# Graph attention on one Trainium2 core: the value products of a group in one block of 96 matmuls instead of three blocks of 32

## The chip, the cores and the metric

The kernel runs on one core of a Trainium2 chip. The metric is the device time of one launch in microseconds, the median over several runs. Engines are named as the profile names them: PE (TensorE matmul) with PEld (its weight loads), DVE (VectorE), ACT (ScalarE), POOL (GpSimd) and SP (SyncE, which issues the DMAs).

## What is computed

```python
# x: 64 graphs x 128 nodes x 384, adj: 64 x 128 x 128; 12 heads of 32
q = (x @ Wq.T).reshape(B, N, 12, 32)
k = (x @ Wk.T).reshape(B, N, 12, 32)
v = (x @ Wv.T + bv).reshape(B, N, 12, 32)
a = jnp.einsum('bnhd,bmhd->bhnm', q, k) * SCALE + adj[:, None]
a = softmax(where(all(a == 0, -1), -inf, a)); a = nan_to_num(a)
o = jnp.einsum('bhnm,bmhd->bnhd', a, v).reshape(B, N, 384)
out = layernorm(x + o @ Wo.T + bo)          # no scale and shift
```

## The kernel before

**Tiling.** Four graphs are a group (GB = 4), so there are 16 groups; four heads are a chunk (HC = 4), so a group has three chunks; one graph in one chunk is a unit, 12 to a group. Projections are split into a high and a low part in fp32r and take nine matmuls each: three parts by three blocks of the 384 inputs. Scores, transposes and value products are fp32, and each takes two instruction records in the scores and value products: 32 records for the scores of a chunk (16 products with 32 rows of weights, four heads side by side) and 32 for the values of a chunk (16 products with 32 columns of weights).

**Stages of a group g.** `project_qk(g, i)` (L644), i = 0 to 5, gives keys and queries of the three chunks in turn, and ACT copies each out of PSUM (`copy_qk`, L320). `scores(g, c)` (L680) fills the four banks `ps_scores`. DVE turns them into negated logits with the adjacency added and takes the row maxima (`minus_logits`, L415, sixteen per chunk), ACT takes the exponentials with their sums (`exp_unit`, L310), DVE forms the row scales (L429, L436), POOL multiplies (`scale`, L258). `transposes(g, c)` (L689) writes the transposed probabilities into the same `ps_scores` banks, and ACT copies them to `probs_T` (`copy_probs_T`, L326; for group 0 DVE does it, `first_probs_T`, L467). `project_v` (L654) makes the values, which DVE copies with the bias (`v_copy`, L454). `values(g, c)` (L701) multiplies values and `probs_T` into the one bank `ps_oT`; ACT rounds that to `oT_hi` (`round_oT`, L333) and DVE takes the rest as `oT_lo` (`low_oT`, L445). `project_out` (L664) makes the output of one graph, and DVE adds the residual (`residual`, L475) and normalises.

**PSUM.** Of eight banks four are `ps_scores`, one is `ps_oT`, three are `ps_proj`, which projections share by the tables `QK_BANK`, `V_BANK`, `OUT_BANK`.

**Order.** Every engine has its own program, written out by hand, with semaphores between them. One body per group has three steps s = 0, 1, 2; bodies 2 to 14 run in a loop, the others are written out for the start and the end (`prev` false means that there is no group before, `nxt` false that none follows). What PE does in a body with both neighbours:

| step | PE, in this order |
|---|---|
| 0 | values(g-1, 1); scores(g, 0); keys and queries 2, 3; transposes(g-1, 2); keys and queries 4, 5 |
| 1 | values(g-1, 2); scores(g, 1); project_v 0, 1, 2; transposes(g, 0); project_v 3; project_out(g-1, 0) |
| 2 | values(g, 0); scores(g, 2); project_out(g-1, 1 to 3); transposes(g, 1); keys and queries 0, 1 of g+1 |

Ahead of the transposes PE waits for all logits of the step's scores, since both use `ps_scores`. `scores(g, c)` waits for the ACT copies of its keys and queries (`qk_copied`). On ACT a step runs: `round_oT`, two `exp_unit`, four `copy_probs_T`, two `exp_unit`, with the copies of keys and queries between the units of step 0 and behind the two last units of step 2 (in step 2 `round_oT` stands ahead of `copy_probs_T`). On DVE steps 0 and 1 begin with `low_oT`, then the sixteen `minus_logits`; in step 2 one `residual` stands ahead of them, and `low_oT(g, 0)` comes later. The last group (body 15 from step 2, and the end) has an order of its own.

Of the kernel before, what the change touches and what calls it, by code (L numbers as in the profile page):

```python
# [14 lines left out]
GB = 4  # L15


def graph_attention(nc, x, xT, adj, wqT, wkT, wvT, woT, bv, bo, out):
# [9 lines left out]
    SCALE = float(HID) ** -0.5  # L28
    A_RING, E_RING, PT_RING = 4, 12, 4
    WARM_UP = 10  # L30
# [3 lines left out]
    with ctx:  # L34
# [55 lines left out]
        QK_BANK = (0, 1, 0, 1, 2, 0)  # L90
        V_BANK = (1, 2, 0, 1)
        OUT_BANK = (2, 0, 1, 2)
# [59 lines left out]
        def oT_slot(g, c):  # L152

            return NC + c if c < 2 and known(g, GROUPS - 1) else c

        def bodies(engine, body):
# [138 lines left out]
        def _(act):  # L295
# [26 lines left out]
            def copy_probs_T(g, u):  # L322
                act.wait_ge(transposed, at(g, UNITS, u))
                if u % GB == 0:
                    act.wait_ge(values_done, at(g, STEPS, u // GB - 1))
                nc.scalar.copy(probs_T[:, u % PT_RING].rearrange("p h n -> p (h n)"), ps_scores[u % GB][:]) \  # L326
                    .then_inc(probs_T_done, 1)

            def round_oT(g, c, first):
                act.wait_ge(values_done, at(g, STEPS, c))  # L330
                if c == 0 and not first and not known(g, GROUPS - 1):
                    act.wait_ge(out_product, at(g - 1, GB, GB - 1))
                nc.scalar.copy(oT_hi[:, oT_slot(g, c)], ps_oT[:]).then_inc(oT_hi_done, 1)  # L333

            def body(g, prev2, prev, cur, nxt):
                if not cur and nxt:
                    copy_qk(0, 0)
                    copy_qk(0, 1)
                    round_weight("v")
                    round_weight("o")  # L340
                for s in range(STEPS):
                    w = chunk_of(g, s - 2, prev, cur)
                    if w and s < 2:
                        round_oT(*w, first=False)
                    if cur:
                        exp_unit(g, GB * s, prev)
                        if s == 0:
                            copy_qk(g, 2)
                        exp_unit(g, GB * s + 1, prev)
                        if s == 0:  # L350
                            copy_qk(g, 3)
                    if w and s == 2:
                        round_oT(*w, first=not prev)
                    if (t := chunk_of(g, s - 1, prev, cur)) and (prev or not cur):
                        for j in range(GB):
                            copy_probs_T(t[0], GB * t[1] + j)
                    if cur:
                        exp_unit(g, GB * s + 2, prev)
                        if s == 0:
                            copy_qk(g, 4)  # L360
                        if s == 2 and nxt:
                            copy_qk(g + 1, 0)
                        exp_unit(g, GB * s + 3, prev)
                        if s == 0:
                            copy_qk(g, 5)
                        if s == 2 and nxt:
                            copy_qk(g + 1, 1)
# [4 lines left out]
        def _(dve):  # L372
# [70 lines left out]
            def low_oT(g, c):  # L443
                dve.wait_ge(oT_hi_done, at(g, STEPS, c))
                nc.vector.tensor_tensor(oT_lo[:, oT_slot(g, c)], ps_oT[:], oT_hi[:, oT_slot(g, c)].bitcast(F32), ALU.subtract) \  # L445
                    .then_inc(oT_lo_done, 1)
# [16 lines left out]
            def first_probs_T(u):  # L463
                dve.wait_ge(transposed, at(0, UNITS, u))
                if u == GB:
                    dve.wait_ge(values_done, at(0, STEPS, 0))
                nc.vector.tensor_copy(probs_T[:, u % PT_RING].rearrange("p h n -> p (h n)"), ps_scores[u % GB][:]) \  # L467
                    .then_inc(probs_T_done, 1)
# [78 lines left out]
            def body(g, prev2, prev, cur, nxt):  # L547
# [3 lines left out]
                for s in range(STEPS):  # L551
                    if cur and not nxt and s == 2:
                        last_third_step(g)
                        continue
                    w = chunk_of(g, s - 2, prev, cur)
                    if w and s < 2:
                        low_oT(*w)
                    if cur:
# [21 lines left out]
                    if cur:  # L580
                        absolute_max(g, GB * s + 1)
                        scale_of_rows(g, GB * s + 1)
                    if w and s == 2:
                        low_oT(*w)
                    if prev and cur and s == 2:
# [30 lines left out]
        def _(pe):  # L616
# [52 lines left out]
            def scores(g, c, prev):  # L669
                pe.wait_ge(qk_copied, at(g, 2 * NC, 2 * c + 1))  # L670
                if known(g, GROUPS - 1) and c == 2:

                    pe.wait_ge(probs_T_done, at(g, UNITS, GB - 1))
                if c or prev:
                    pe.wait_ge(logits_done, at(g, UNITS, GB * c - 1))
                for b in range(GB):
                    nodes = slice(b * N, (b + 1) * N)
                    for h in range(HC):
                        head = slice(h * HD, (h + 1) * HD)
                        last = pe.matmul(ps_scores[h][:, nodes], q_sb[head, c, nodes], k_sb[head, c, nodes],  # L680
                                         start=True, stop=True)
                last.then_inc(scores_done, 1)
# [9 lines left out]
            def values(g, c, very_first):  # L692
                pe.wait_ge(probs_T_done, at(g, UNITS, GB * c + GB - 1))
                if c == 0:
                    pe.wait_ge(v_done, at(g, GB, GB - 1))
                if not very_first:
                    pe.wait_ge(oT_lo_done, at(g, STEPS, c - 1))
                for b in range(GB):
                    for h in range(HC):
                        ch = (c * HC + h) * HD  # L700
                        last = pe.matmul(ps_oT[h * HD:(h + 1) * HD, b * N:(b + 1) * N], v[:, b, ch:ch + HD],  # L701
                                         probs_T[:, b, h], start=True, stop=True)
                last.then_inc(values_done, 1)

            def first_half(g, s, prev2, prev, outs=(1, 2, 3)):
# [10 lines left out]
                if s == 1:  # L716
                    if not prev:
                        pe.wait_ge(w_lo_done["v"], 1)
                    for b in range(3):
                        pe.wait_ge(qk_copied, at(g, 2 * NC, 3 + b))  # L720
                        project_v(g, b)
                if s == 2 and prev:
                    for b in outs:
                        pe.wait_ge(*((v_done, at(g, GB, b + 1)) if b < 3 else (y_done, at(g - 1, GB, 0))))
                        if b == 0:
# [3 lines left out]
                if s == 2 and not prev:  # L729

                    for i in range(2):
                        pe.wait_ge(v_done, at(g, GB, 2 + i))
                        project_qk(g + 1, i, passes=(0, 1))

            def second_half(g, s, prev2, prev, nxt):
# [5 lines left out]
                if s == 1:  # L741
                    pe.wait_ge(v_done, at(g, GB, 0))
                    project_v(g, 3)
                    if prev and nxt:
                        pe.wait_ge(v_done, at(g, GB, 1))
                        pe.wait_ge(w_lo_done["o"], 1)
# [16 lines left out]
            def body(g, prev2, prev, cur, nxt):  # L763
# [15 lines left out]
                for s in range(STEPS):  # L779
                    if not nxt and s == 2:  # L780
# [8 lines left out]
                        return  # L789
                    if w := chunk_of(g, s - 2, prev, cur):  # L790
                        values(*w, very_first=w[0] is g and not prev and w[1] == 0)
                    scores(g, s, prev)
# [38 lines left out]
```

## Time and profile before

| | us |
|---|---|
| median of 3 runs (lowest, highest) | 625.04 (624.89, 626.09) |
| profiled execution, its own time | 625.7 |
| its span, from the first to the last instruction | 623.9 |

The mean granted TensorE clock of the profiled execution is 0.991 of full speed. In the rows of a timeline the first number is the start in us from the beginning of the span and the second the length; rows of the same kind are merged and carry their count.

### The profile page before, as it was taken

Reading aid. Unit: us, or ns where it says so; the run is one execution under the profiler, and the core shown is the slowest. Engines: PE = TensorE matmul, PEld = TensorE weight load, DVE = VectorE, ACT = ScalarE, POOL = GpSimd, SP = SyncE. Lnnn points to the kernel's source line nnn. Section 1 sums busy time; section 2 is a strip of 40 time slices with the busy share of each in tenths; the row PEclk is TensorE's granted clock in tenths of the full one; section 3 lists DMA queues with packets and bytes.
Section 4 is the critical chain, followed back from the end, with each engine's and each line's share of the span. In section 5 each row is a group of like instructions: output and inputs, shape, how many; then the busy total and the mean of one; then the engine's idle time right before and its main releaser. Section 6 shows DMA issues by size and latency. Waiting matters only on the chain.

```text
span 623.9 us, 19025 instructions
## 1 busy us (share of the span) xinstructions
PE 605.3 (97%) x5856; PEld 532.4 (85%) x5856; DVE 561.4 (90%) x2562; ACT 469.7 (75%) x1869; POOL 372.3 (60%) x392
## 2 busy tenths in 40 slices
PE   6978999999999999999999999999999999999995
PEld 4867989889898897989889898897989889898894
DVE  5887899989999999899999999999899999999986
ACT  3848688777877878688777877878688777877891
POOL 2567474675737566574675837566574675837751
PEclk9979999999999999999999999999999999999998
DMA  8210031220313103031220313103031220313102
GB/s 288 76 47 23 3 119 54 87 83 0 118 50 118 50 5 129 34 118 50 86 82 0 118 50 118 50 8 130 30 118 50 93 75 0 118 50 102 52 2 101
DMA packets 30694, 44.97 MB, mean 72 GB/s; under 512 B 1232, under 2 KB 28368, under 8 KB 30672
## 3 DMA queue, kind: packets, MB, share of 16 engines
q1 hardware_dynamic: 30672, 44.70, 20.7%
q8 instruction: 11, 0.18, 0.1%
q14 instruction: 11, 0.09, 0.0%
HBM read 32.11 MB, written 12.58 MB: 72 GB/s over the span
## 4 chain that ended last, share of the span: by engine, by line
PE 91%; DVE 3%; ACT 1%; DMA 1%; SPq 1%; issue 1%; POOLq 0%; POOL 0%; DVEq 0%
PE ps_proj L644 30%; PE ps_proj L664 16%; PE ps_proj L654 16%; PE ps_scores L689 13%; PE ps_scores L680 8%; PE ps_oT L701 8%; DMA wo_raw<-in_woT 1%; DVE neg_logits L415 1%; ACT probs L310 1%; DVE probs_T L467 1%; DVE abs_max L423 0%; SPq L181 0%; DVE v L454 0%; SPq L192 0%; SPq L186 0%
## 5 line engine op out<-in xcount | busy, mean ns | idle before, releaser
L310 ACT ACTIVATE probs<-neg_logits,neg_max 128x128 f32<-128x128 f32 x768 | 300.1, 403 | 105.9 <-DVE neg_max L415 105.9
L258 POOL TENSOR_TENSOR probs<-probs,row_scale 128x512 f32<-128x512 f32 x192 | 204.1, 1066 | 227.0 <-DVE row_scale L436 226.4
L415 DVE CUSTOM_DVE_ANT_0 neg_logits<-ps_scores,neg_adj 128x128 f32<-128x128 f32 x768 | 165.7, 285 | 4.2 <-PE ps_scores L680 3.9
L310 ACT ACTIVATION_READ_ACCUMULATOR probs<-neg_logits,neg_max 128x1 f32 x768 | 153.6, 200 | 0.0
L423 DVE TENSOR_REDUCE abs_max<-neg_logits 128x4 f32<-128x512 f32 x192 | 125.9, 676 | 0.0
L326 ACT COPY probs_T<-ps_scores 128x512 f32<-128x512 f32 x184 | 94.3, 601 | 15.5 <-PE ps_scores L689 15.4
L689 PE MATMUL ps_scores<-ident,probs 128*128 128x128 f32 x768 | 91.6, 272 | 0.0
L689 PEld LDWEIGHTS ps_scores<-ident,probs 128*128 128x128 f32 x768 | 86.6, 141 | 3.5 <-DVE neg_max L415 0.2
L664 PE MATMUL ps_proj<-wo_hi,oT_hi 128*128 128x384 f32 x189 | 65.9, 349 | 0.0
L664 PE MATMUL ps_proj<-wo_hi,oT_lo 128*128 128x384 f32 x189 | 64.0, 338 | 0.0
L664 PE MATMUL ps_proj<-wo_lo,oT_hi 128*128 128x384 f32 x189 | 63.9, 338 | 0.0
L415 DVE DVE_READ_ACCUMULATOR2_ANT neg_max<- 128x1 f32 x768 | 63.5, 83 | 0.0
L248 POOL TENSOR_TENSOR x_rows<-x_rows,bo_rows 128x384 f32<-128x384 f32 x60 | 58.8, 1012 | 0.0
L680 PE MATMUL ps_scores<-k_sb,q_sb 32*128 32x128 f32 x1536 | 57.2, 286 | 0.7 <-ACT q_sb L320 0.7
L701 PE MATMUL ps_oT<-probs_T,v 128*32 128x128 f32 x1536 | 52.7, 279 | 4.9 <-DVE v L454 3.3
L680 PEld LDWEIGHTS ps_scores<-k_sb,q_sb 32*128 32x128 f32 x1536 | 48.0, 189 | 10.8 <-issue 9.7
L272 POOL TENSOR_TENSOR xT_lo<-xT_raw,xT_hi 128x512 fp32r<-128x512 f32 x45 | 57.2, 1303 | 0.0
L701 PEld LDWEIGHTS ps_oT<-probs_T,v 128*32 128x32 f32 x1536 | 39.7, 111 | 20.4 <-issue 18.2
L445 DVE TENSOR_TENSOR oT_lo<-ps_oT,oT_hi 128x512 fp32r<-128x512 f32 x48 | 33.0, 688 | 23.1 <-ACT oT_hi L333 23.1
L436 DVE SCALAR_TENSOR_TENSOR row_scale<-abs_max,inv_sum 128x4 f32<-128x4 f32 x192 | 45.4, 236 | 6.3
L654 PE MATMUL ps_proj<-wv_hi,xT_hi 128*128 128x384 f32 x192 | 46.8, 352 | 0.0
L496 DVE TENSOR_SCALAR y<-y,mean_var,inv_std 128x384 f32<-128x384 f32 x60 | 46.0, 826 | 0.0
(70 smaller groups left out, 1048.0 us busy)
## 6 DMA issues: line engine op xcount, KB each, us to landing
xT_raw<-in_xT SPq DMA_DIRECT2D x15, 768.0 KB, 5.6
x_rows<-in_x SPq DMA_DIRECT2D x15, 768.0 KB, 4.5
out<-y SPq DMA_DIRECT2D x15, 768.0 KB, 3.6
adj_raw<-in_adj SPq DMA_DIRECT2D x16, 256.0 KB, 3.7
xT_raw<-in_xT SPq DMA_DIRECT2D x3, 256.0 KB, 4.4
x_last<-in_x SPq DMA_DIRECT2D x1, 768.0 KB, 6.0
out<-y_last SPq DMA_DIRECT2D x4, 192.0 KB, 2.0
wv_raw<-in_wvT SPq DMA_DIRECT2D x1, 576.0 KB, 7.3
```

Of the source, the lines that this page charges most:

```text
L248: nc.gpsimd.tensor_tensor(x_rows[:, b], x_rows[:, b], bo_rows[:], ALU.add).then_inc(bo_added, 1)
L258: nc.gpsimd.tensor_tensor(e, e, row_scale[:, u % E_RING].unsqueeze(2).to_broadcast([P, HC, N]), ALU.mult).then_inc(probs_scaled, 1)
L310: last = nc.scalar.activation(probs[:, r, h], neg_logits[:, u % A_RING, h], ACT.Exp, scale=-1.0, bias=neg_max[:, r, h:h + 1], accum_out=ex ...
L326: nc.scalar.copy(probs_T[:, u % PT_RING].rearrange("p h n -> p (h n)"), ps_scores[u % GB][:]) \
L415: last = nc.vector.tensor_tensor_reduce(out=neg_logits[:, u % A_RING, h], in0=ps_scores[h][:, b * N:(b + 1) * N], in1=neg_adj[:, b], scale ...
L423: nc.vector.tensor_reduce(abs_max[:, u % E_RING], neg_logits[:, u % A_RING], AX_X, ALU.max, apply_absolute_value=True).then_inc(abs_done, 1)
L644: last = pe.matmul(ps_proj[QK_BANK[i]][:], parts[n][0][:, kc, cols], parts[n][1][:, kc], start=(n == 0 and kc == 0), stop=(n == 2 and kc = ...
L654: last = pe.matmul(ps_proj[V_BANK[b]][:, 0:HID], x_part[:, kc, nodes], w_part[:, kc], start=(n == 0 and kc == 0), stop=(n == 2 and kc == N ...
L664: last = pe.matmul(bank[:, 0:HID], o_part[:, oT_slot(g, kc), nodes], w_part[:, kc], start=(kc == 0 and n == 0), stop=(kc == NC - 1 and n = ...
L680: last = pe.matmul(ps_scores[h][:, nodes], q_sb[head, c, nodes], k_sb[head, c, nodes], start=True, stop=True)
L689: last = pe.transpose(ps_scores[b][:, h * N:(h + 1) * N], probs[:, u % E_RING, h], ident[:])
L701: last = pe.matmul(ps_oT[h * HD:(h + 1) * HD, b * N:(b + 1) * N], v[:, b, ch:ch + HD], probs_T[:, b, h], start=True, stop=True)
```

## The change

Values of group g-1 leave step 2 of body g-1 and step 0 of body g; all three chunks are made in step 1 of body g, ahead of `scores(g, 1)`: 96 records in a row, chunk 0 into `ps_oT`, chunk 1 into `ps_proj[1]`, chunk 2 into `ps_proj[2]`. ACT and DVE do their three `round_oT` and three `low_oT` at the head of step 1. `probs_T` has twelve places instead of four. `scores` waits by itself for the `probs_T` copies that free its banks, which the wait of `values` did before. `V_BANK` is turned so that the second and third graphs' values follow into the banks that `low_oT` frees. Group 15 keeps its order at the end.

```diff
-    A_RING, E_RING, PT_RING = 4, 12, 4
+    A_RING, E_RING, PT_RING = 4, 12, 12
-        V_BANK = (1, 2, 0, 1)
+        V_BANK = (0, 1, 2, 0)
+        def oT_bank(g, c):
+            return ps_oT if c == 0 or known(g, GROUPS - 1) else ps_proj[c]
 ...
 # ACT, copy_probs_T
                 if u % GB == 0:
-                    act.wait_ge(values_done, at(g, STEPS, u // GB - 1))
+                    act.wait_ge(values_done, at(g - 1, STEPS, u // GB))
 # ACT, body
                 for s in range(STEPS):
-                    w = chunk_of(g, s - 2, prev, cur)
-                    if w and s < 2:
-                        round_oT(*w, first=False)
+                    if prev and cur and s == 1:
+                        for c in range(NC):
+                            round_oT(g - 1, c, first=not prev2)
 ...
-                    if w and s == 2:
-                        round_oT(*w, first=not prev)
+                    if cur and not nxt and s == 2:
+                        round_oT(g, 0, first=False)
 # DVE, first_probs_T
-                if u == GB:
-                    dve.wait_ge(values_done, at(0, STEPS, 0))
 # DVE, body
-                    w = chunk_of(g, s - 2, prev, cur)
-                    if w and s < 2:
-                        low_oT(*w)
+                    if prev and cur and s == 1:
+                        for c in range(NC):
+                            low_oT(g - 1, c)
 ...
-                    if w and s == 2:
-                        low_oT(*w)
 # PE, scores
-                if known(g, GROUPS - 1) and c == 2:
-                    pe.wait_ge(probs_T_done, at(g, UNITS, GB - 1))
+                if c > 1 or prev:
+                    pe.wait_ge(probs_T_done, at(g, UNITS, GB * (c - 1) - 1))
 # PE, values
-                if not very_first:
+                if not very_first and (c == 0 or known(g, GROUPS - 1)):
                     pe.wait_ge(oT_lo_done, at(g, STEPS, c - 1))
+                if c and not known(g, GROUPS - 1):
+                    pe.wait_ge(qk_copied, at(g + 1, 2 * NC, 2 + c))
 ...
-                        last = pe.matmul(ps_oT[h * HD:(h + 1) * HD, b * N:(b + 1) * N], v[:, b, ch:ch + HD],
-                                         probs_T[:, b, h], start=True, stop=True)
+                        last = pe.matmul(oT_bank(g, c)[h * HD:(h + 1) * HD, b * N:(b + 1) * N], v[:, b, ch:ch + HD],
+                                         probs_T[:, GB * c + b, h], start=True, stop=True)
 # PE, first_half, step 1 (project_v 0 to 2)
-                        pe.wait_ge(qk_copied, at(g, 2 * NC, 3 + b))
+                        if b == 0:
+                            pe.wait_ge(qk_copied, at(g, 2 * NC, 5))
+                        elif prev:
+                            pe.wait_ge(oT_lo_done, at(g - 1, STEPS, b))
+                        else:
+                            pe.wait_ge(qk_copied, at(g, 2 * NC, 2 + b))
 # PE, body
-                    if w := chunk_of(g, s - 2, prev, cur):
-                        values(*w, very_first=w[0] is g and not prev and w[1] == 0)
+                    if prev and s == 1:
+                        for c in range(STEPS):
+                            values(g - 1, c, very_first=not prev2)
                     scores(g, s, prev)
```

The waits for `v_done` ahead of `project_out` and of the next group's keys and queries follow the turned `V_BANK`.

## Rows read from the trace of the kernel before

**Rows 1.** The page's busy times of the engines.
```profile
PE 605.3 (97%) x5856; PEld 532.4 (85%) x5856; DVE 561.4 (90%) x2562; ACT 469.7 (75%) x1869; POOL 372.3 (60%) x392
```

**Rows 2.** Busy times and clock of a window one period long (stretch, length, engines, PEclk).
```profile
273.37:310.77 37.40, 37.40 (x367) 33.05 (x367) 34.56 (x160) 29.30 (x118) 23.06 (x24) 1.00 0.20 68
```

**Rows 3.** Timeline of PE, one group in the loop (start, length, what).
```profile
285.04 0.86 PE L644 MATMUL ps_proj<-xT_lo,wq_hi 128*128 128x512 f32 x3
285.83 1.08 PE L701 MATMUL ps_oT<-probs_T,v 128*32 128x128 f32 x32
286.85 1.17 PE L680 MATMUL ps_scores<-k_sb,q_sb 32*128 32x128 f32 x32
287.95 0.79 PE L654 MATMUL ps_proj<-wv_hi,xT_hi 128*128 128x384 f32 x3
...
292.74 1.91 PE L689 MATMUL ps_scores<-ident,probs 128*128 128x128 f32 x16
...
298.76 1.17 PE L680 MATMUL ps_scores<-k_sb,q_sb 32*128 32x128 f32 x32
...
304.74 1.91 PE L689 MATMUL ps_scores<-ident,probs 128*128 128x128 f32 x16
...
309.99 0.85 PE L644 MATMUL ps_proj<-xT_lo,wq_hi 128*128 128x512 f32 x3
310.77 1.08 PE L701 MATMUL ps_oT<-probs_T,v 128*32 128x128 f32 x32
```

**Rows 4.** Timeline of PE, the first 52 us.
```profile
11.78 0.84 PE L644 MATMUL ps_proj<-xT_lo,wq_hi 128*128 128x512 f32 x3
13.29 1.17 PE L680 MATMUL ps_scores<-k_sb,q_sb 32*128 32x128 f32 x32 [0.68 <-ACT q_sb L320]
...
22.92 0.86 PE L644 MATMUL ps_proj<-xT_lo,wq_hi 128*128 128x512 f32 x3
23.71 1.17 PE L680 MATMUL ps_scores<-k_sb,q_sb 32*128 32x128 f32 x32
...
36.42 1.93 PE L701 MATMUL ps_oT<-probs_T,v 128*32 128x128 f32 x32 [3.31 <-DVE v L454]
...
44.08 1.91 PE L689 MATMUL ps_scores<-ident,probs 128*128 128x128 f32 x16
...
49.98 1.17 PE L680 MATMUL ps_scores<-k_sb,q_sb 32*128 32x128 f32 x32
```

**Rows 5.** Timeline of ACT, the same group as rows 3.
```profile
286.98 0.59 ACT L333 CAST oT_hi<-ps_oT 128x512 fp32r<-128x512 f32 x1
...
310.90 0.59 ACT L320 COPY q_sb<-ps_proj 128x512 f32<-128x512 f32 x1
```

**Rows 6.** Timeline of DVE, the same group.
```profile
287.60 0.69 DVE L445 TENSOR_TENSOR oT_lo<-ps_oT,oT_hi 128x512 fp32r<-128x512 f32 x1 [0.81 <-ACT oT_hi L333]
...
299.51 0.16 DVE L436 SCALAR_TENSOR_TENSOR row_scale<-abs_max,inv_sum 128x4 f32<-128x4 f32 x1
300.26 0.56 DVE L475 TENSOR_TENSOR y<-ps_proj,x_rows 128x384 f32<-128x384 f32 x1 [0.58 <-PE ps_scores L680]
...
304.11 0.08 DVE L415 DVE_READ_ACCUMULATOR2_ANT neg_max<- 128x1 f32 x1
```

**Rows 7.** Timeline of DVE, group 0.
```profile
32.15 2.47 DVE L467 COPY probs_T<-ps_scores 128x512 f32<-128x512 f32 x4
...
36.47 1.94 DVE L461 CAST xT_hi<-xT_raw 128x512 fp32r<-128x512 f32 x3
...
40.44 0.29 DVE L415 CUSTOM_DVE_ANT_0 neg_logits<-ps_scores,neg_adj 128x128 f32<-128x128 f32 x1 [1.75 <-PE ps_scores L680]
...
43.83 0.08 DVE L415 DVE_READ_ACCUMULATOR2_ANT neg_max<- 128x1 f32 x1
```

**Rows 8.** PE in two windows of the start (stretch, length, PE busy, PEclk, DMA).
```profile
12.00:24.00 12.00, 10.83 (x79) 1.00 0.56 207
36.00:40.00 4.00, 3.58 (x64) 0.50 0.01 4
```

More of the change, by code:

```diff
@@ L332, in round_oT @@
                     act.wait_ge(out_product, at(g - 1, GB, GB - 1))
-                nc.scalar.copy(oT_hi[:, oT_slot(g, c)], ps_oT[:]).then_inc(oT_hi_done, 1)
+                nc.scalar.copy(oT_hi[:, oT_slot(g, c)], oT_bank(g, c)[:]).then_inc(oT_hi_done, 1)
             def body(g, prev2, prev, cur, nxt):
@@ L341, in body @@
                 for s in range(STEPS):
-                    w = chunk_of(g, s - 2, prev, cur)
-                    if w and s < 2:
-                        round_oT(*w, first=False)
+                    if prev and cur and s == 1:
+                        for c in range(NC):
+                            round_oT(g - 1, c, first=not prev2)
+                    if prev and not cur and s < 2:
+                        round_oT(g - 1, s + 1, first=False)
                     if cur:
@@ L444, in low_oT @@
                 dve.wait_ge(oT_hi_done, at(g, STEPS, c))
-                nc.vector.tensor_tensor(oT_lo[:, oT_slot(g, c)], ps_oT[:], oT_hi[:, oT_slot(g, c)].bitcast(F32), ALU.subtract) \
+                nc.vector.tensor_tensor(oT_lo[:, oT_slot(g, c)], oT_bank(g, c)[:], oT_hi[:, oT_slot(g, c)].bitcast(F32),
+                                        ALU.subtract) \
                     .then_inc(oT_lo_done, 1)
@@ L723, in first_half @@
                     for b in outs:
-                        pe.wait_ge(*((v_done, at(g, GB, b + 1)) if b < 3 else (y_done, at(g - 1, GB, 0))))
+                        pe.wait_ge(*((v_done, at(g, GB, 3 if b else 2)) if b < 3 else (y_done, at(g - 1, GB, 0))))
                         if b == 0:
@@ L731, in first_half @@
                     for i in range(2):
-                        pe.wait_ge(v_done, at(g, GB, 2 + i))
+                        pe.wait_ge(v_done, at(g, GB, GB - 1))
                         project_qk(g + 1, i, passes=(0, 1))
@@ L744, in second_half @@
                     if prev and nxt:
-                        pe.wait_ge(v_done, at(g, GB, 1))
+                        pe.wait_ge(v_done, at(g, GB, 2))
                         pe.wait_ge(w_lo_done["o"], 1)
```

## The prediction, made before the changed kernel was run

> **What bounds the kernel now.** I read the page first: PE is busy 97% of the span, DVE 90%, ACT 75% [rows 1]. To see whether that 97% is a real bound I took the busy times of one period in the loop: PE is busy for all of its 37.40 us at the full clock, while DVE, ACT and POOL each have time left [rows 2]. So in the loop every microsecond added to PE's queue, or spent waiting in it, is a microsecond of the kernel, 14 times over from the first scores of group 1 (49.98 [rows 4]) to the first scores of group 15. Then I read PE's timeline for the order and the price of each block [rows 3], its timeline in the first 52 us, where the same blocks stand without a neighbour [rows 4], and the timelines of ACT and DVE for when they reach the copies and the logits [rows 5 to 7].
>
> **The value products.** A block of 32 costs 1.01 to 1.02 us from its start to that of the scores behind it (285.83 to 286.85). Scores that follow a projection directly start 0.79 us after the last three matmuls of the projection do (22.92 to 23.71 [rows 4]), and values that follow one also 0.79 (285.04 to 285.83 [rows 3]). So going in costs the same for either, and a values block taken out of steps 0 and 2 gives back its whole 1.01 us. Inside a block, 32 records span 1.08 us, of which the last one is about 0.27 long (an estimate, from the mean of the records), so each starts 0.81/31 = 0.026 us after the one before. A block of 96 then costs 1.01 + 64 x 0.026 = 2.67 us. Per group: three blocks out, -3.03; one in, +2.67; sum -0.36 us. What is saved are two ends of a block, 0.18 us each. No row shows the two places inside the new block where bank and semaphore change. Their bounds are nothing and the price of a block's end, 0.18 each, so the saving lies between 0.36 and 0 per group. I take 0.36, since PE passes from one projection to the next over a wait without a gap: all nine-matmul groups stand in an unbroken period [rows 2].
>
> **What stood under the moved block.** In step 0 of before, values(g-1, 1) lie between the projection of query 0 of the group and scores(g, 0), which read the ACT copy of that very query. That copy can't start before the projection ends: it begins at 310.90 and ends at 311.49 [rows 5], while PE works on values from 310.77 to 311.78 [rows 3]. The copy is hidden by the block, and the change takes the block away. The same pair stands bare once in this trace, in the first group: the last three matmuls of the projection start at 11.78 and the scores at 13.29, 1.51 us later instead of 0.79, with ACT's copy as the releaser [rows 4]. That is a stall of 0.72 us with an ACT that waits ready. In the loop ACT comes from its last exponential and starts the copy at 310.90; its end at 311.49, plus 0.04 for the signal (an estimate of mine, between nothing and a tenth), puts the scores at 311.53, against 310.77 without a wait: 0.76 us. ACT is not earlier in the changed kernel: its four copies of transposes in step 2 wait for PE's transposes either way, and everything behind them follows at the same distance. So +0.76 per group (0.72 to 0.80). DVE's logits, the exponentials and the transposes of the step are queued behind these scores; they shift with them, and PE with all of them.
>
> **Step 2, where DVE gets less room.** From transposes(g, 0) at 292.74 to scores(g, 2) at 298.76 PE takes 6.02 us, with 1.01 of values in it; after the change 5.01. DVE's chain in that stretch hangs on the transposes (ACT copies them, then exponentials, then sums) and ends at 299.67, which is 6.93 behind the transposes [rows 6]. Before, DVE then waits 0.58 for the scores and begins the residual at 300.26, 7.52 behind. Scores 1.01 earlier allow 6.51; DVE comes at 6.97. Its logits are complete 3.93 us later (300.26 to 304.19), at 10.90. PE wants its transposes at 12.00 - 1.01 = 10.99. In group 0, where PE waited for just this, they started 0.18 after the last logits (43.90 to 44.08 [rows 4, 7]). So PE waits 10.90 + 0.18 - 10.99 = 0.09 us; bounds nothing and 0.28 (if it needs the 0.37 that stand between both in step 0). +0.09.
>
> **Step 1, the new drain.** Chunk 2 ends 2.67 us after the block starts. ACT's rounding takes 0.59 and DVE's subtraction about 0.65 [rows 5, 6], so the last `low_oT` is done some 4.0 us in. DVE can take the logits of scores(g, 1) from about 4.1 in (2.67 plus the 1.43 that it needed behind the start of the scores at 286.85), sixteen at 0.21 each end at 7.5, and PE's transposes come at 2.67 + 1.10 + 4.79 = 8.56. `project_v` 1 and 2 need their banks at about 5.3 and 6.9. Cost nothing, covered by 1.0 us of projection; with a drain later than that each tenth is 0.1 per group.
> The Trainium skill (TensorEngine Tiling, PSUM Bottleneck) says that packing small matmuls speeds up TensorE but not the emptying of PSUM, so that the copies may become the bottleneck. By that rule the block of 96 would wait for its copies; it is the fourth case below.
>
> Twelve places in `probs_T` and other semaphores on ACT cost nothing: those waits ask for values long done. `project_v` 0 now waits for the copy of query 2, which ends at 286.98 [rows 5], 2.9 us before it is needed in the longer block.
>
> **The loop** then gains or loses -0.36 + 0.76 + 0.09 = +0.49 us a period, 14 x 0.49 = +6.9.
>
> **The start.** Group 0 has no values in step 2 any more. PE had waited 3.31 us for them, until v of the last graph was copied, and its clock was then at half: values took 1.93 instead of 1.08 [rows 4, 8]. Now scores(0, 2) wait only for the transposes' copies, done at 34.62, and DVE finds them ready when it comes from rounding the next input (38.41, plus two small operations): it starts at 38.7 instead of 40.44 [rows 7]. That is 1.75 us; on top the values of group 0, 1.01, no longer stand ahead of scores(1, 0) at 49.98. Together -2.8. Bounds: -1.0 if the clock falls again and its late rise eats the rest, -3.4 if DVE's spared subtraction (0.6) counts too.
>
> **The end.** Body 15 still makes values(14, all) in step 1: 2.67 instead of 1.01, +1.66. Its step 2 is as before.
>
> **Sum.** 6.9 - 2.8 + 1.7 = +5.8 us on a span of 623.9. The profiled execution was 625.7, so 631.5; the median of the runs, 625.04, lies 0.7 under it: 630.8.
>
> **Rivals.**
> 1. My case, the copy of query 0 comes bare and costs more than the block saves: 630.8. Chance 0.55.
> 2. The same, but the changes of bank and semaphore inside the block cost as much as two ends (0.36): 15 x 0.36 = 5.4 more, 636.2. For it: no row shows such a change between matmuls that follow at 26 ns. Against: the projections pass theirs unseen. 0.17.
> 3. The other side: the stall is not seen or made good, as by slack which I take for none. Without it the sum is 5.8 - 14 x 0.76 = -4.8, 620.2, faster. It decides when the stall is below 0.76 - 5.8/14 = 0.35 us. Against it: the bare pair of the first group, and a PE that has no idle time to give. 0.08.
> 4. DVE becomes late, in step 1 behind three subtractions or in step 2 by all its 0.46: 14 x (0.46 - 0.09) = 5.2 more, 636.0. For it: DVE is busy 34.56 of 37.40 and I find 0.1 to spare in two steps. 0.13.
> 5. The clock. After the 3.31 us of waiting PE ran at 0.50 of its 2.4 GHz; behind the short stalls of the first 24 us, 0.68 us the longest there, it kept 1.00 [rows 8]. If a stall of 0.76 brought it down in every period, at the price seen behind 36.42 (values 0.85 and scores as much again), the kernel would lose 14 x 1.7 = 24, 655. 0.03. The Trainium skill (TensorE: Matmul & The Clock Gate, A second HAM failure mode) describes such micro-idles between groups of matmuls pulling the clock down; the first 24 us speak against it here.
> 6. The change makes no difference, as the parts cancel: 625.0. 0.04.
>
> **Range.** Case 1 alone: stall 0.72 to 0.80, step 2 from 0 to 0.28, start from -3.4 to -1.0, taken together 627.5 to 634.5. With cases 2 and 4 the upper end goes to 637; 3, 5 and 6 stay out. A measurement here can tell 0.2% (1.25 us) from no change: faster 0.08, same 0.05, slower 0.87.
>
> **What would show it.** PE's timeline in the loop: one row of 96 value records 2.67 us ahead of scores (a larger number: case 2). Ahead of scores(g, 0) an idle stretch of about 0.7 us released by ACT's `q_sb`, 14 to 15 times, near 10.6 us in the table of waits; if it is missing, case 3. A period of 37.9 instead of 37.40. Ahead of the transposes of step 2 a small wait on DVE's `neg_max`; if it is 0.4, or stands in step 1, case 4. Scores(1, 0) near 47.2. PEclk at 1.00 behind each stall. I would be wrong above all if the engines' order at the seam of two groups differs from what I read, or PE's queue of 96 short matmuls runs dry for a reason that blocks of 32 do not show.

## The result, and the profile after

The changed kernel is slower: 639.6 us (638.42 to 640.08, 4 runs) against 625.57 us (624.89 to 626.36, 4 runs), a ratio of 1.0222 with a 95% interval of 1.0209 to 1.0234. That is 14.0 us where 5.8 were forecast; 639.6 lies above the range of 627 to 637. The profiled execution took 638.42 us, the shortest of the four, and its span is 636.5, 12.6 more than that of before. All rows of after in this section are of that execution.

The page's busy times of the changed kernel:

```profile
PE 603.5 (95%) x5856; PEld 532.2 (84%) x5856; DVE 563.1 (88%) x2562; ACT 472.1 (74%) x1869; POOL 371.8 (58%) x392
```

PE is busy for 1.8 us less than in [rows 1] and the span is 12.6 longer, so it is idle for 14.4 us more. The question is where it stands idle. The busy times of one period in the loop (stretch, length, then PE, PEld, DVE, ACT and POOL with their instructions, clock, DMA share, GB/s):

```profile
290.14:328.38 38.24, 37.33 (x368) 33.05 (x367) 34.64 (x160) 29.47 (x118) 23.03 (x24) 1.00 0.20 69
```

A period is 38.24 us against 37.40 in [rows 2]; PE is idle for 0.91 of it where it had not been idle at all, still at the full clock. The table of waits (engine, line, what released it: us in total, times, longest):

```profile
PE ps_scores L684 <- ACT q_sb L324: 14.5, 16, 2.0
...
DVE y L481 <- issue: 2.5, 13, 0.2
```

The first row is the forecast stall on the copied query, 16 times (two of them in the start: the 0.68 of the first group, which the kernel before has too, and one of 2.0). The second is one that the forecast did not have: thirteen times, as often as the loop runs, DVE stands 0.2 us ahead of the residual, and nothing that the profile shows released it. PE's timeline of one group in the loop shows where both are felt:

```profile
290.14 1.08 PE L708 MATMUL ps_oT<-probs_T,v 128*32 128x128 f32 x32
291.04 1.93 PE L708 MATMUL ps_proj<-probs_T,v 128*32 128x128 f32 x64
292.89 1.17 PE L684 MATMUL ps_scores<-k_sb,q_sb 32*128 32x128 f32 x32
...
298.79 1.91 PE L693 MATMUL ps_scores<-ident,probs 128*128 128x128 f32 x16
...
303.80 1.17 PE L684 MATMUL ps_scores<-k_sb,q_sb 32*128 32x128 f32 x32
...
309.90 1.96 PE L693 MATMUL ps_scores<-ident,probs 128*128 128x128 f32 x16
311.62 0.94 PE L648 MATMUL ps_proj<-xT_hi,wk_hi 128*128 128x512 f32 x3
...
315.19 0.86 PE L648 MATMUL ps_proj<-xT_lo,wq_hi 128*128 128x512 f32 x3
316.92 1.17 PE L684 MATMUL ps_scores<-k_sb,q_sb 32*128 32x128 f32 x32 [0.86 <-ACT q_sb L324]
```

Read it against [rows 3], from the bottom up:
- **The seam of two groups.** Scores(g, 0) follow the projection by 1.73 us (315.19 to 316.92). Without a wait it is 0.79, so the stall is 0.94, where 0.76 was forecast.
- **Step 2.** From scores to transposes 6.10 us (303.80 to 309.90), and 1.72 for the transposes. Before it was 5.98 (298.76 to 304.74) and 1.66 (304.74 to 306.40, the row below). So +0.18, where +0.09 was forecast.
- **Step 1.** Scores to transposes take 5.90 us (292.89 to 298.79): no wait behind the triple drain.
- **The block of 96** costs 2.75 (290.14 to 292.89) where 2.67 was forecast: its first 32 take 0.90 instead of 0.83 until the second bank begins, the other 64 take 1.85. So the three blocks become cheaper by 0.28 a group, not by 0.36.

The row of the kernel before that follows the transposes of step 2:

```profile
306.40 0.95 PE L644 MATMUL ps_proj<-xT_hi,wk_hi 128*128 128x512 f32 x3
```

The same two places outside the loop, where the bodies are written out (group 1 and the first scores of the loop's first body, then group 15):

```profile
74.67 1.17 PE L684 MATMUL ps_scores<-k_sb,q_sb 32*128 32x128 f32 x32
80.57 1.91 PE L693 MATMUL ps_scores<-ident,probs 128*128 128x128 f32 x16
82.23 0.93 PE L648 MATMUL ps_proj<-xT_hi,wk_hi 128*128 128x512 f32 x3
...
85.80 0.87 PE L648 MATMUL ps_proj<-xT_lo,wq_hi 128*128 128x512 f32 x3
87.53 1.17 PE L684 MATMUL ps_scores<-k_sb,q_sb 32*128 32x128 f32 x32 [0.87 <-ACT q_sb L324]
...
582.87 0.86 PE L648 MATMUL ps_proj<-xT_lo,wq_hi 128*128 128x512 f32 x3
584.40 1.17 PE L684 MATMUL ps_scores<-k_sb,q_sb 32*128 32x128 f32 x32 [0.68 <-ACT q_sb L324]
```

Group 15's scores come 1.53 us behind the projection, a stall of 0.74, close to the 0.76 forecast. Step 2 of body 1 takes 5.90 and 1.66 (74.67, 80.57, 82.23), without a wait. In the loop both are worse by 0.2, and 87.53 is so already (1.73) although no branch back has been taken before it. What differs inside the loop is that a wait's threshold is worked out from the loop's register and is no constant. ACT and DVE at those two places of the loop (the copy of query 0 on ACT, then the end of DVE's stretch of step 2):

```profile
316.11 0.57 ACT L324 COPY q_sb<-ps_proj 128x512 f32<-128x512 f32 x1
```

```profile
305.49 0.16 DVE L443 SCALAR_TENSOR_TENSOR row_scale<-abs_max,inv_sum 128x4 f32<-128x4 f32 x1
305.84 0.56 DVE L481 TENSOR_TENSOR y<-ps_proj,x_rows 128x384 f32<-128x384 f32 x1 [0.19 <-issue]
```

The copy ends at 316.68 and PE starts 0.24 later; I had taken 0.04 for the signal. The residual starts 0.35 behind the row scale; in [rows 6] the scores were awaited there, for 0.58, which would hide such a thing.

**The start.** PE's timeline (the first values projection, transposes and scores of group 0, keys of group 1, transposes, scores(1, 0)), and its clock in one window:

```profile
25.57 0.77 PE L658 MATMUL ps_proj<-wv_hi,xT_hi 128*128 128x384 f32 x3 [0.53 <-ACT q_sb L324]
...
30.36 1.91 PE L693 MATMUL ps_scores<-ident,probs 128*128 128x128 f32 x16
...
34.89 1.17 PE L684 MATMUL ps_scores<-k_sb,q_sb 32*128 32x128 f32 x32 [1.05 <-issue]
38.72 1.62 PE L648 MATMUL ps_proj<-xT_hi,wk_hi 128*128 128x512 f32 x3 [2.66 <-DVE xT_hi L469]
...
43.98 2.19 PE L693 MATMUL ps_scores<-ident,probs 128*128 128x128 f32 x16
...
49.56 1.17 PE L684 MATMUL ps_scores<-k_sb,q_sb 32*128 32x128 f32 x32 [1.98 <-ACT q_sb L324]
```

```profile
38.00:42.00 4.00, 3.28 (x8) 0.50 0.01 4
```

The wait for the last values is gone, but the next thing that PE needs, the rounded input of group 1, comes 2.66 us late, and behind 1.05 and 2.66 us of waiting the granted clock is 0.50 again. Keys and queries take 5.26 us (38.72 to 43.98), the transposes come late, and scores(1, 0) start at 49.56, not near 47.2: 0.42 us earlier than in [rows 4], where 2.8 were forecast.

The first row shows a wait that the kernel before does not have. With the turned `V_BANK` the first values projection needs the bank of query 2, and in group 0 no value block stands ahead of it. It starts 1.70 us behind scores(0, 1) (23.87) instead of 1.11 (23.71 to 24.82), which makes 0.6 later. The first transposes start at 30.36 against 29.62; from there to scores(1, 0) it is 19.20 us against 20.36, so 1.16 are gained there.

The whole of the 12.6 us of span, part by part:

| part | before | after | difference | forecast |
|---|---|---|---|---|
| up to scores(1, 0) | 49.98 | 49.56 | -0.42 | -2.8 |
| from there to scores(15, 0), 14 periods | 523.60 | 534.84 | +11.24 | +6.9 |
| from there to the end | 50.32 | 52.10 | +1.78 | +1.7 |

### The profile page after: what moved, and what is told of

Same layout as the page of the kernel before. It is cut to its first block, busy times and chain, and to the rows that moved or that the text cites. A ratio compares the mean times of both kernels' runs of the same rounds, so it can differ in the third digit from the quotient of the medians.

```text
span 636.5 us, 19050 instructions
## 1 busy us (share of the span) xinstructions
PE 603.5 (95%) x5856; PEld 532.2 (84%) x5856; DVE 563.1 (88%) x2562; ACT 472.1 (74%) x1869; POOL 371.8 (58%) x392
## 4 chain that ended last, share of the span: by engine, by line
PE 78%; ACT 14%; issue 3%; DVE 2%; DMA 1%; SPq 1%; ACTq 0%; POOLq 0%; POOL 0%; DVEq 0%
PE ps_proj L648 21%; PE ps_proj L668 16%; PE ps_proj L658 15%; PE ps_scores L693 11%; ACT probs L314 8%; PE ps_scores L684 8%; PE ps_proj L708 4%; ACT probs_T L331 4%; PE ps_oT L708 3%; DMA wo_raw<-in_woT 1%; ACT q_sb L324 1%; DVE neg_logits L422 1%; DVE probs_T L473 0%; SPq L185 0%; ACT k_sb L324 0%
## 5 line engine op out<-in xcount | busy, mean ns | idle before, releaser
L314 ACT ACTIVATION_READ_ACCUMULATOR probs<-neg_logits,neg_max 128x1 f32 x768 | 151.0, 197 | 0.0
L331 ACT COPY probs_T<-ps_scores 128x512 f32<-128x512 f32 x184 | 94.1, 596 | 16.3 <-PE ps_scores L693 14.4
L648 PE MATMUL ps_proj<-xT_hi,wk_hi 128*128 128x512 f32 x141 | 45.3, 430 | 3.9 <-DVE xT_hi L469 2.7
L658 PE MATMUL ps_proj<-wv_hi,xT_lo 128*128 128x384 f32 x192 | 43.8, 337 | 0.0
L658 PE MATMUL ps_proj<-wv_lo,xT_hi 128*128 128x384 f32 x192 | 43.8, 337 | 0.0
```

What stands on the lines that cost most here:

```text
L314: last = nc.scalar.activation(probs[:, r, h], neg_logits[:, u % A_RING, h], ACT.Exp, scale=-1.0, bias=neg_max[:, r, h:h + 1], accum_out=ex ...
L648: last = pe.matmul(ps_proj[QK_BANK[i]][:], parts[n][0][:, kc, cols], parts[n][1][:, kc], start=(n == 0 and kc == 0), stop=(n == 2 and kc = ...
L658: last = pe.matmul(ps_proj[V_BANK[b]][:, 0:HID], x_part[:, kc, nodes], w_part[:, kc], start=(n == 0 and kc == 0), stop=(n == 2 and kc == N ...
```

## The experiments

The theory that came out of the two traces has three parts: the bare query copy (S, some 0.75 a period); waits with a register threshold that come to light where a queue has run empty (some 0.19 at the seam and 0.27 in step 2, in the 13 bodies of the loop); and a fall of the clock at the start. The rivals: the branch of the loop itself, a block of 96 that is slow for a reason of its own, and a clock loss that follows the stalls everywhere. Each kernel was timed beside the kernel before on the same chip.

**1 and 2. The loop written out**, in the kernel after (a1) and, as a control, in the kernel before (b1).

```diff
-            with engine.Fori(2, GROUPS - 1) as g:
+            for g in range(2, GROUPS - 1):
```

> The changed kernel with bodies 2 to 14 written out instead of looped; nothing else differs. In the trace of the changed kernel the loop costs 38.24 us a period, 0.35 more than forecast, while the bodies outside the loop show what was forecast: the stall ahead of scores(15, 0) is 0.74 us beyond a gap without a wait instead of 0.94, and body 1 has no wait ahead of the transposes of step 2 (5.90 us from scores to transposes instead of 6.10, and 1.66 instead of 1.72 us for the transposes). Theory L (a blocking wait whose threshold comes from the loop's register, with more such waits behind it, costs 0.2 to 0.3 us of queue time once no queued work covers it): the stall falls to 0.74 and the wait ahead of the transposes goes, the period falls to 37.8, 13 periods give 5.5 us less, about 634 us. Rival A (the 0.2 us belong to the state of the engines in mid-kernel, ACT and DVE later than in the first and the last bodies): period stays at 38.2 and the time at 639 to 640.

> Control: the kernel before with the same bodies written out. Theory L: PE's queue is never empty in that loop (period 37.40 with PE busy throughout, the same in body 1), so the register waits are covered and the time stays within 0.2% of 625.5. If unrolling gives a gain in itself (loop branch, instruction loading), this one falls by as much as the changed kernel does, 5 us.

Measured: a1 633.45 us (632.92 to 633.99), before 625.48, ratio 1.0123 (1.0101 to 1.0145); b1 625.35, ratio 1.0000 (0.9989 to 1.0011). PE's timeline of a1, the same stretch:

```profile
302.55 1.17 PE L684 MATMUL ps_scores<-k_sb,q_sb 32*128 32x128 f32 x32
...
308.44 1.91 PE L693 MATMUL ps_scores<-ident,probs 128*128 128x128 f32 x16
310.11 0.95 PE L648 MATMUL ps_proj<-xT_hi,wk_hi 128*128 128x512 f32 x3
...
313.69 0.86 PE L648 MATMUL ps_proj<-xT_lo,wq_hi 128*128 128x512 f32 x3
315.22 1.17 PE L684 MATMUL ps_scores<-k_sb,q_sb 32*128 32x128 f32 x32 [0.68 <-ACT q_sb L324]
```

and of DVE in a1's step 2:

```profile
304.14 0.16 DVE L443 SCALAR_TENSOR_TENSOR row_scale<-abs_max,inv_sum 128x4 f32<-128x4 f32 x1
304.32 0.56 DVE L481 TENSOR_TENSOR y<-ps_proj,x_rows 128x384 f32<-128x384 f32 x1
```

The stall at the seam is 0.74 (1.53 less 0.79), step 2 takes 5.89 and 1.67, and DVE starts the residual 0.18 behind the row scale instead of 0.35. A period is 37.78 instead of 38.24; 13 x 0.46 = 6.0, and 639.6 - 633.45 is 6.15. Before, where PE never ran empty in the loop, writing it out is worth nothing. So 6 of the 14 us exist only in a loop, and only in the changed kernel.

**3. Which part of the loop: the branch or the waits.** a2 keeps the loop and turns the order of the three waits ahead of the scores, so that the one that blocks stands last.

```diff
             def scores(g, c, prev):
-                pe.wait_ge(qk_copied, at(g, 2 * NC, 2 * c + 1))
                 if c > 1 or prev:
                     pe.wait_ge(probs_T_done, at(g, UNITS, GB * (c - 1) - 1))
                 if c or prev:
                     pe.wait_ge(logits_done, at(g, UNITS, GB * c - 1))
+                pe.wait_ge(qk_copied, at(g, 2 * NC, 2 * c + 1))
```

> The changed kernel with the waits of scores in another order: the one that blocks (copy of the query) last, those for the copied transposes and the logits, long fulfilled, ahead of it. Theory L: what stands behind the blocking wait is worked off before it, so the scores start about 0.05 instead of 0.24 us behind the end of ACT's copy, stall 0.94 to about 0.75 to 0.85, 13 times: 1 to 2.5 us less, 637 to 638.5. Rival A, or a theory in which only the loop's branch at the seam costs: no change, 639.6.

Measured: 636.86 us (636.34 to 637.08), ratio 1.0179 (1.0156 to 1.0201). PE at the seam of a2, then ACT's copy:

```profile
315.01 0.86 PE L648 MATMUL ps_proj<-xT_lo,wq_hi 128*128 128x512 f32 x3
316.55 1.17 PE L684 MATMUL ps_scores<-k_sb,q_sb 32*128 32x128 f32 x32 [0.68 <-ACT q_sb L324]
```

```profile
315.92 0.57 ACT L324 COPY q_sb<-ps_proj 128x512 f32<-128x512 f32 x1
```

The projection to the scores is 1.54, the stall 0.75: the 0.19 are gone with the loop and its branch still there. The copy ends at 316.49 and the scores start 0.06 later, where it was 0.24; in a1, with the waits in their old order but constant thresholds, it is 0.06 too (315.16 to 315.22). 13 x 0.19 = 2.5, and 639.6 - 636.86 is 2.7. They were the two waits behind the blocking one, which PE works off only when it is released. The other 3.4 of the 6 us come with step 2: a1 takes 0.26 less than after there (7.56 instead of 7.82 from the scores to what follows the transposes), 13 times. a2 leaves step 2 as it is (6.10 us from scores to transposes).

The Trainium skill (Runtime: NRT & Kernel Launch, Instruction fetch mechanics) says that a taken branch breaks the sequential prefetch of instructions, and names this as a reason why kernels prefer full unrolling. No run here shows such a cost: b1 is not faster than before, but there a queue that is ahead could hide it, as it hides the waits. In the changed kernel the 0.19 go with the branch in place, and the lateness of step 2 arises in the middle of a body.

**4. The block of chunk 0 put back between projection and scores** (a3): values(g-1, 0) in step 0, chunks 1 and 2 as a block of 64 in step 1, still none in step 2.

```diff
-                    if prev and s == 1:
-                        for c in range(STEPS):
+                    if prev and s < 2:
+                        for c in ((0,), (1, 2))[s]:
                             values(g - 1, c, very_first=not prev2)
```

and so for `round_oT` on ACT and `low_oT` on DVE.

> One part of the change undone: values of chunk 0 (32 records) with their rounding and subtraction stand at the head of step 0 ahead of scores(g, 0) again, chunks 1 and 2 (64 records) in step 1; step 2 has none, as in the changed kernel. Theory S (the copy of query 0 is bare because the value block left): the stall of 0.94 goes, one end of a block comes back (0.1 to 0.18), the period is 38.24 - 0.94 + 0.15 = 37.45 and the time about 639.6 - 15 x 0.79 = 628; what remains over before is the wait ahead of the transposes of step 2, 0.2 to 0.27. Rival B (the long run of short matmuls or the triple drain is what costs): the period stays above 37.9, time above 634.

Measured: 625.2 us (624.76 to 626.09), ratio 0.9999 (0.9989 to 1.0008), a period of 37.44. PE in a3, from step 2 across the seam:

```profile
296.53 1.17 PE L684 MATMUL ps_scores<-k_sb,q_sb 32*128 32x128 f32 x32
...
302.64 1.96 PE L693 MATMUL ps_scores<-ident,probs 128*128 128x128 f32 x16
...
307.94 0.86 PE L648 MATMUL ps_proj<-xT_lo,wq_hi 128*128 128x512 f32 x3
308.73 1.08 PE L708 MATMUL ps_oT<-probs_T,v 128*32 128x128 f32 x32
309.74 1.17 PE L684 MATMUL ps_scores<-k_sb,q_sb 32*128 32x128 f32 x32
```

The stall is gone and nearly the whole loss with it. Step 2 still takes 6.11. The time came out some 3 us under what was expected. 1.6 of them are the start of the profiled execution (scores(1, 0) at 48.00 instead of 49.56), and that is luck in the main: a6 below, the same program up to there, has them at 49.34, with the clock low for longer. Another 0.7 are that the median of the kernel after lies 1.2 above its profiled execution and that of a3 0.4.

**5. The control to that** (a8): the same blocks of 32 and 64 as in a3, but chunk 0 in step 2, where the kernel before had it, and nothing between projection and scores.

```diff
+                    if s == 2:
+                        values(g, 0, very_first=not prev)
                     if prev and s == 1:
-                        for c in range(STEPS):
+                        for c in (1, 2):
                             values(g - 1, c, very_first=not prev2)
```

and so for `round_oT` on ACT and `low_oT` on DVE.

> The mirror of the variant with chunk 0 back in step 0: chunk 0 is back in step 2 instead (values(g, 0) ahead of scores(g, 2), its rounding and subtraction where they were in the kernel before), chunks 1 and 2 stay in step 1, step 0 has none. As many blocks and records as in that variant (period 37.44, time 625.2). Theory S (what counts is whether anything stands between the projection of query 0 and scores(g, 0)): the stall of 0.94 stays, the wait of the transposes of step 2 goes (DVE has its 1.01 us again), the period is 37.26 + 0.94 = 38.2, time 638 to 640. Rival B (the block of 96 or the triple drain is what costs): a block of 64 as in the variant, so the period falls to 37.5 and the time to about 626.

Measured: 638.0 us (636.78 to 639.1), before 625.75, ratio 1.0192 (1.0175 to 1.0209), a period of 38.21. PE in a8:

```profile
305.69 1.17 PE L686 MATMUL ps_scores<-k_sb,q_sb 32*128 32x128 f32 x32
...
311.66 1.91 PE L695 MATMUL ps_scores<-ident,probs 128*128 128x128 f32 x16
...
316.91 0.85 PE L650 MATMUL ps_proj<-xT_lo,wq_hi 128*128 128x512 f32 x3
318.66 1.17 PE L686 MATMUL ps_scores<-k_sb,q_sb 32*128 32x128 f32 x32 [0.90 <-ACT q_sb L324]
```

Block sizes are equal in a3 and a8 and the times are 12.8 us apart; what decides is whether a block covers the copy of the query. With a block in step 2 again, DVE waits for the scores as before and step 2 takes 5.97: PE is not held there. What is lost is the stall of 0.96 (1.75 less 0.79) less the 0.14 that the block of 64 saves (1.88 instead of twice 1.01): 0.82, and the period is 0.81 longer than before's.

**6. The stall filled** (a9): five unread matmuls, 0.8 us of PE work into a bank that is free, between the projection of query 0 and scores(g, 0) in bodies 2 to 15 of the kernel after. Nothing reads them.

```diff
+            def fill(n):
+                for _ in range(n):
+                    pe.matmul(ps_oT[:, 0:HID], w_hi["v"][:, 0, 0:P], w_hi["v"][:, 0], start=True, stop=True)
 ...
+                    if prev2 and s == 0:
+                        fill(5)
                     scores(g, s, prev)
```

> The changed kernel with 5 matmuls that nobody reads (0.17 us each, 0.8 us together, into the free bank of the values) between the projection of query 0 and scores(g, 0) in bodies 2 to 15: work is added, none is taken away. Theory S: PE waits 0.94 us there for ACT, so 0.8 us fit under it; the time stays within 1 us of 639.6 (the period at 38.2). If the stretch were PE's own work or its queue's (branch, waits to be worked off one after the other), the added work would lengthen the period by 0.8 us, 11 us in all, to 651.

Measured: 638.5 us (637.96 to 638.77), ratio 1.0204 (1.0187 to 1.0221). PE in a9:

```profile
315.47 0.86 PE L648 MATMUL ps_proj<-xT_lo,wq_hi 128*128 128x512 f32 x3
316.18 1.05 PE L777 MATMUL ps_oT<-wv_hi 128*128 128x384 f32 x5
317.20 1.17 PE L684 MATMUL ps_scores<-k_sb,q_sb 32*128 32x128 f32 x32
```

1.73 us from projection to scores, with the work as without it. Some 0.8 us fit in there for nothing, so what sets this time is the wait for ACT's copy with what stands behind it in the queue (the 0.19 of a2), and not PE's own work.

**7. The start** (a4): the kernel after with unread matmuls in group 0's step 2 and ahead of scores(1, 0), to keep PE at work while it waits: 5 before and 14 after scores(0, 2), 10 before scores(1, 0).

> The changed kernel with extra matmuls at the start that nobody reads (weights of v with themselves into the bank of the values, still free): 5 ahead of scores(0, 2), 14 behind them, 10 ahead of scores(1, 0), each about 0.17 us, in the three stretches in which PE waited 1.05, 2.66 and 1.98 us. Nothing else differs. Theory C (the start gained 0.4 instead of 2.8 us because these waits brought the clock to 0.50 of full speed, so that the projections behind them took 5.2 instead of 2.8 us): the clock stays at 1.00, scores(1, 0) come at about 47.4 instead of 49.56, and the second fall of the clock at 50 to 54 us, seen in two variants and worth 1.5 us, goes; 2 to 3.5 us less, 636 to 637.5. Rival D (the chain through DVE, POOL's low part of the input and ACT's copies sets the start, whatever the clock): scores(1, 0) stay at 49 to 49.6, time within 1 us of 639.6.

Measured: 636.53 us (635.41 to 637.46), before 626.07, ratio 1.0166 (1.0148 to 1.0185), which lies outside the interval of after. PE in a4, and its clock in the window of above:

```profile
31.21 1.91 PE L693 MATMUL ps_scores<-ident,probs 128*128 128x128 f32 x16
...
48.49 1.17 PE L684 MATMUL ps_scores<-k_sb,q_sb 32*128 32x128 f32 x32 [0.23 <-ACT q_sb L324]
```

```profile
38.00:42.00 4.00, 4.00 (x20) 1.00 0.02 4
```

With PE at work the clock stays at 1.00, and scores(1, 0) come 17.28 us behind the first transposes instead of 19.20. So 1.9 of the missing 2.4 us were the clock. They start at 48.49 and not at the expected 47.4; 0.85 of that is that the first transposes came later in this execution (31.21 against 30.36). The size of 1.9 rests on one execution of each: a3, a5 and a6, the same program up to there, took 18.10, 18.07 and 19.20 us for this stretch, with the clock low for shorter or longer, and 17.28 lies below all of them.

**8 and 9. Step 2: how much of it is DVE's lateness, how much the loop.** a5 is a3 with the last of DVE's three roundings of the next input moved out of the stretch that comes late, behind the third residual of step 2; a6 is a3 with the loop written out.

```diff
-                        for kc in range(NC):
+                        for kc in range(NC - 1 if prev else NC):
                             round_xT(g + 1, kc)
 ...
+                        round_xT(g + 1, NC - 1)
```

> Chunk 0 back in step 0 as in the variant before (625.2 us, period 37.44, scores(g, 2) to transposes 6.11 us), and DVE's third rounding of the next input (0.65 us) moved from the end of step 1 behind the logits and residuals of step 2. Theory W (scores of step 2 come 1.01 us earlier than DVE, which reaches its logits late, so the transposes wait about 0.2 us): the distance falls to 5.9, the transposes to 1.66 us, the period to about 37.2, time 625.2 - 13 x 0.26 = 621.8. Rival (the 0.2 us are the price of the register waits on PE alone, with DVE in time): no change, 625.

> Chunk 0 back in step 0, bodies 2 to 14 written out. Theory L (register waits uncovered at the transposes of step 2): the period falls from 37.44 to about 37.2 as in body 1, time 621.8. If the wait is DVE's lateness alone and has nothing to do with the loop: 625.

Measured: a5 621.64 us (621.39 to 622.72), ratio 0.9938 (0.9919 to 0.9956); a6 621.96 us (621.33 to 623.05), ratio 0.9936 (0.992 to 0.9953); periods of 37.18 and 37.17. PE in a5:

```profile
295.69 1.17 PE L685 MATMUL ps_scores<-k_sb,q_sb 32*128 32x128 f32 x32
...
301.58 1.91 PE L694 MATMUL ps_scores<-ident,probs 128*128 128x128 f32 x16
```

Step 2 is down to 5.89 us, with the loop kept. Either cure takes away 0.26 of a3's period: DVE had so little time left that the extra 0.17 of its waits in the loop made it late, and it needs both to be late. That the 0.17 are DVE's waits, as the 0.19 are PE's, is argued from a2 and not shown by itself: a1 and a6 show only that they come with the loop. They are there in the kernel before too, where they cost no time: its residual starts 1.50 us behind the scores in the loop (298.76 to 300.26, [rows 3, 6]) and 1.25 written out (297.98 to 299.23 in b1). Both kernels beat the kernel before by 0.6%.

**10. Both cures together** (a7): a5 with unread matmuls at the start (5, 14 and 5).

> Chunk 0 back in step 0, the third rounding moved as above, and extra matmuls at the start (5, 14 and 5) that nobody reads. Theories W and C add up: 621.8 less 1.5 to 2.5 us for the clock of the start, 619.5 to 620.5, the fastest so far. If the clock isn't what the start loses, 621.8.

Measured: 621.36 us (621.16 to 621.67), ratio 0.9932 (0.9915 to 0.9948). A miss: scores(1, 0) start at 47.38 instead of 48.42 in a5, but the period behind them is 37.48 instead of 37.17, and the gain over a5, 0.3 us, can't be told from none.

## Why the prediction was wrong

It forecast a loss, and for a reason that the runs bear out, but less than half of its size. By its own steps:

- **The bare query copy.** Right as a mechanism, and most of the loss: with the block back (a3) the loss is gone, with the same blocks elsewhere (a8) it is there. The term was mis-sized: 0.76 forecast, 0.94 in the loop, 0.74 outside it; that is some 2.3 us of the miss. The step that failed was "plus 0.04 for the signal": I read the price of the awakening in group 0, from constants, and carried it into a loop. Behind the blocking wait stood two more that the change itself had added to or left there, worth 0.19 (a2).
- **The value products.** 0.28 saved and not 0.36, as 2.75 is paid and not 2.67, some 1.1 us of the miss. Inside the bounds of 0 to 0.36. The place is the first 32 records, 0.90 instead of 0.83, which is less than half of a block's end.
- **Step 2.** +0.18 against +0.09, inside the bounds of 0 to 0.28, some 1.0 us of the miss. I had found DVE 0.1 to spare; its waits in the loop cost 0.17, which [rows 6] could not show, as they were hidden behind the scores. Written out (a1), step 2 costs nothing. The output matmuls pass 0.08 quicker than before when PE waits for nothing there (5.90 for 5.98, with the same work); why, no run tells.
- **Step 1.** Right: 5.90 us from scores to transposes, no wait behind three roundings and three subtractions. The rule of the PSUM Bottleneck in the Trainium skill (TensorEngine Tiling) did not come to bear: behind this block every copy was in time.
- **The start.** Failed, and outside its own bounds of -3.4 to -1.0: -0.42. I took the saved wait at its full size, though the cause of the late bound, "if the clock falls again", stood in the text. What I did not ask is what PE waits for next: the rounded input of group 1, 2.66 us. The clock fell around this wait as it had around the 3.31 of before, and by a4 that cost 1.9. A second term stood at nothing: "`project_v` 0 now waits for the copy of query 2, ... 2.9 us before it is needed in the longer block". In group 0 there is no such block ahead of it, and the wait costs 0.6. Without these two the start would have gained about what was forecast (-2.9).
- **The end.** Right: +1.78 for +1.66.
- **Profiled execution and median.** I let the median lie 0.7 under the profiled execution, as before. After, it lies 1.2 above it: 1.9 us more. In the traces of a1 and a2 the clock falls a second time, behind the wait of 2 us ahead of scores(1, 0), and the body of group 1 takes 39.33 us instead of the 37.97 of after's profiled execution. That other executions of after do the same would account for most of the 1.2; their traces were not taken, so it is not shown.

The window of a1 where that is read (stretch, length, PE busy, clock):

```profile
49.00:52.00 3.00, 2.81 (x36) 0.75 0.28 81
```

Together: the loop 4.3 us too low, the start 2.4, the end 0.1, the median against the profiled execution 1.9, in all 8.7 of the 8.8 by which 630.8 missed 639.6. Of the rivals, the second (636.2, the inside of the block) and the fourth (636.0, a late DVE) each hold a small part, 0.08 and, with the loop's waits, 0.18 a period; neither alone would have given the time. The third, no stall, and the sixth, no difference, are refuted. The fifth is refuted for the loop: the granted clock is 1.00 across a period with a stall of 0.94 in it. The Trainium skill (TensorE: Matmul & The Clock Gate, A second HAM failure mode) describes a kernel whose short idle times between groups of matmuls come often enough to pull the clock down; with one stall of 0.94 in 38 us the trace shows nothing of the kind, and it falls only around the longer waits of the start.

## What to carry to other kernels

Before a block of work is moved, look at what lies under it on the other engines: a short block between a product and its consumer may be the only cover of a copy, and then its price in the queue (1.0 us here) is not what its removal is worth. A wait that never blocks is free only as long as its engine's queue is ahead; where an engine will run empty, put the wait that blocks last, and read the price of waking up from the same kind of body, loop or written out. And where a wait is taken away, ask what is awaited next, and for how long, before its time is booked as a gain.

## What the runs showed of the hardware

- Two waits whose threshold comes from a loop's register, behind one that blocks, cost 0.19 us on PE: from the end of ACT's copy to the scores it is 0.24 us in the loop, 0.06 with the two ahead of the blocking wait (a2) and 0.06 written out (a1). What stands ahead of the residual on DVE takes 0.17 us more in the loop than written out (a1), and 0.25 more in the kernel before (b1). There all of it is hidden: 625.35 written out, 625.48 looped.
- A stall of 0.94 us every 38 us left TensorE's granted clock at 1.00. Behind 1.05 and 2.66 us of waiting, with some 1.2 us of work between, it was 0.50; with filler in the waits it stayed at 1.00. Behind a wait of 2.0 us it was 0.75 over the next 3 us in a1 and 1.00 in the profiled execution of after, where the same wait stands: whether the clock falls there, and for how long, differs from one execution to the next.
- Blocks of value products of 32, 64 and 96 records cost 1.01, 1.88 and 2.75 us: 0.87 for each 32 more, also over a change of bank and semaphore.
